# A one-core transformer layer: q and k projected with 512-column products, and narrower low products in LoRA

### Which function is being tuned?

```python
x = x + fake_quant(layernorm(x)) @ fake_quant(ctx)      # x: 2 x 128 x 2048
qkv = layernorm(x) @ attn_qkvw + attn_qkvb              # 2048 x 6144, fp32
x = x + softmax_attention(qkv, heads=32, hd=64) @ attn_ow + attn_ob
y = layernorm(x)
logits = y @ W_router.T                                 # 8 experts, the top 2 of them
h = einsum("nd,erd->ner", y, A)                         # rank 16 each
out = x + y @ W_base.T + b_base + expert_sum(h * combine, B) * 2
```

### What does the change do?

`xT_hi` and `xT_lo` become two halves of one array, side by side for each k-tile. A q or k product with `w_hi` now takes both at once as 512 moving columns, into one bank for each tile: the left half of the bank collects the products with x's high part, the right half those with its low part. The products with `w_lo` (256 columns, into the left half) come behind all the high ones of the piece. A piece of q or k is now two tiles by eight k-tiles instead of four tiles by four k-tiles, loaded in two halves by rows of 256 columns; the first pair of tiles uses SET_A and the second SET_B, for q and for k alike. ScalarE stores the left half with the bias, VectorE adds the right half, and TensorE waits for `qk_stored` pair by pair. All weight pieces are loaded by two issues each. In LoRA the product with x's low part has 136 columns in place of 272. The start-up (first q and k chunk) follows the same order of pairs.

```diff
@@ -60,8 +60,9 @@
 
 
         x = sb("x", [P, B, D])
-        xT_hi = sb("xT_hi", [P, KT, B * T], f32r)
-        xT_lo = sb("xT_lo", [P, KT, B * T], f32r)
+
+        xT = sb("xT", [P, KT, 2, B * T], f32r)
+        xT_hi, xT_lo = xT[:, :, 0, :], xT[:, :, 1, :]
         attT_hi = sb("attT_hi", [P, KT, B * T], f32r)
         attT_lo = sb("attT_lo", [P, KT, B * T], f32r)
         raw = sb("raw", [P, PIECES, PIECE])
+
+            def straight_piece(source, c, j):
+                width = source.shape[-1] // 2
+                for h in range(2):
+                    part = slice(h * width, (h + 1) * width)
+                    sp.dma_start(raw[:, j, part], source[c, j, :, part]).then_inc(weights_in[j], 16)
+
             def weight_piece(source, c, w, j):
 
                 sp.wait_ge(w_ready, (w - 1) * PIECES + j + 1)
-                width = source.shape[-1]
-                sp.dma_start(raw[:, j, 0:width], source[c, j, :, :]).then_inc(weights_in[j], 16)
-
-            for j in range(PIECES):
-                sp.dma_start(raw[:, j, :], qkv_pieces[0, j, :, :]).then_inc(weights_in[j], 16)
-            with sp.Fori(1, OW0) as c:
+                straight_piece(source, c, j)
+
+            for j in range(PIECES):
+                straight_piece(qkv_pieces, 0, j)
+
+            def halves_piece(c, w, i):
+
+                pair, half = i // 2, i % 2
+                sp.wait_ge(w_ready, (w - 1) * PIECES + i + 1)
+                for h in range(2):
+                    source = qkv_pieces[c, 2 * half + h, :, :].rearrange("p (k n) -> p k n", k=KP)
+                    sp.dma_start(raw[:, i, h * PIECE // 2:(h + 1) * PIECE // 2].rearrange("p (k n) -> p k n", k=KP),
+                                 source[:, :, pair * COLS // 2:(pair + 1) * COLS // 2]).then_inc(weights_in[i], 16)
+
+            for c in (1, 2):
+                for i in range(PIECES):
+                    halves_piece(c, c, i)
+            with sp.Fori(1, GROUPS) as g:
+                for c in range(2):
+                    for i in range(PIECES):
+                        halves_piece(3 * g + c, 3 * g + c, i)
                 for j in range(PIECES):
-                    weight_piece(qkv_pieces, c, c, j)
+                    weight_piece(qkv_pieces, 3 * g + 2, 3 * g + 2, j)
...
-            def store_tile(which, g, t):
-
-                dst, first = (qT, SET_A) if which == 0 else (kT, SET_B)
-                return act.activation(dst[:, t, :], ps[:, first + t // 2, 256 * (t % 2):256 * (t % 2) + 256],
-                                      ACT.Identity, bias=qk_bias[:, bass.ds(which * KT + g * TILES + t, 1)])
-
-            def store_qk(which, g, w, guard=None):
-                act.wait_ge(w_used, PIECES * (w + 1))
+            def store_part(which, g, w, pair, guard=None):
+
+                act.wait_ge(w_used, PIECES * w + 2 * pair + 2)
                 if guard is not None:
                     act.wait_ge(*guard)
-                for t in range(TILES):
-                    ins = store_tile(which, g, t)
-                ins.then_inc(qk_stored, 1)
+                dst, bank = (kT if which else qT), (SET_B if pair else SET_A)
+                for i in range(2):
+                    t = 2 * pair + i
+                    ins = act.activation(dst[:, t, :], ps[:, bank + i, 0:COLS // 2], ACT.Identity,
+                                         bias=qk_bias[:, bass.ds(which * KT + g * TILES + t, 1)])
+                ins.then_inc(qk_part, 1)
 
...
@@ -461,6 +478,9 @@
                 copy_probsT(g, 1)
                 exps(g, 2)
                 exps(g, 3)
+                if store:
+
+                    store_part(0, g + 1, w, 0, (scored, 4 * (g + 1)))
                 split_next(w, 2)
                 att_round(g, 0)
                 copy_probsT(g, 2)
@@ -468,15 +488,16 @@
 
             with act.Fori(1, GROUPS) as g:
                 wq = 3 * g
-                attention_1(g - 1, wq)
-                store_qk(0, g, wq, (scored, 4 * g))
+                attention_1(g - 1, wq, store=True)
+                store_part(0, g, wq, 1)
                 split_next(wq, 3)
                 copy_probsT(g - 1, 3)
                 split_next(wq + 1, 0)
                 att_round(g - 1, 1)
                 split_next(wq + 1, 1)
+                store_part(1, g, wq + 1, 0)
                 split_next(wq + 1, 2)
-                store_qk(1, g, wq + 1)
+                store_part(1, g, wq + 1, 1)
                 split_next(wq + 1, 3)
                 for j in range(PIECES):
                     split_next(wq + 2, j)
+            def store_pair(which, g, pair):
+
+                count = 4 * g + 2 * which + pair + 1
+                dve.wait_ge(qk_part, count)
+                part = (kT if which else qT)[:, 2 * pair:2 * pair + 2, :]
+                bank = SET_B if pair else SET_A
+                dve.tensor_tensor(part, part, ps[:, bank:bank + 2, COLS // 2:COLS], ALU.add).then_inc(qk_stored, 1)
+
...
@@ -756,17 +785,23 @@
                 maxima(g, 3)
                 divide_by_sums(g, 2)
                 divide_by_sums(g, 3)
+                if store:
+                    store_pair(0, g + 1, 0)
                 split(w + 1, 2)
                 att_rest(g, 0)
 
             with dve.Fori(1, GROUPS) as g:
                 wq = 3 * g
-                attention_1(g - 1, wq)
+                attention_1(g - 1, wq, store=True)
+                store_pair(0, g, 1)
                 split(wq + 1, 3)
                 split(wq + 2, 0)
                 att_rest(g - 1, 1)
-                for j in range(1, PIECES):
-                    split(wq + 2, j)
+                store_pair(1, g, 0)
+                split(wq + 2, 1)
+                split(wq + 2, 2)
+                store_pair(1, g, 1)
+                split(wq + 2, 3)
                 for j in range(PIECES - 1):
                     split(wq + 3, j)
                 store_v(g, wq + 2, SET_A)
@@ -964,39 +999,45 @@
                     piece_ready(w, j)
                     tokens_piece(lhs_hi, lhs_lo, j, bank, range(B)).then_inc(w_used, 1)
 
-            def features_product(j, k, t, bank):
-
-                kt = j * KP + k
-                cols = slice(k * COLS + t * P, k * COLS + (t + 1) * P)
-                for n, (wp, a) in enumerate(((w_hi, xT_hi), (w_hi, xT_lo), (w_lo, xT_hi))):
-
-                    ins = pe.matmul(ps[:, bank + t // 2, 256 * (t % 2):256 * (t % 2) + 256],
-                                    wp[:, j, cols], a[:, kt, :], start=kt == 0 and n == 0 and t % 2 == 0,
-                                    stop=kt == KT - 1 and n == 2, skip_group_check=True)
+            def features_high(i, t):
+
+
+                pair, half = i // 2, i % 2
+                for k in range(KT // 2):
+                    kt = half * KT // 2 + k
+                    cols = slice((2 * k + t) * P, (2 * k + t + 1) * P)
+                    pe.matmul(ps[:, (SET_B if pair else SET_A) + t, :], w_hi[:, i, cols],
+                              xT[:, kt, :, :].rearrange("p a n -> p (a n)"),
+                              start=kt == 0, stop=False, skip_group_check=True)
+
+            def features_low(i, t):
+
+                pair, half = i // 2, i % 2
+                for k in range(KT // 2):
+                    kt = half * KT // 2 + k
+                    cols = slice((2 * k + t) * P, (2 * k + t + 1) * P)
+                    ins = pe.matmul(ps[:, (SET_B if pair else SET_A) + t, 0:B * T], w_lo[:, i, cols],
+                                    xT_hi[:, kt, :], start=False, stop=kt == KT - 1, skip_group_check=True)
                 return ins
 
-            def features_piece(w, j, bank):
-
-                piece_ready(w, j)
-                for k in range(KP):
-                    for t in range(TILES):
-                        ins = features_product(j, k, t, bank)
-                ins.then_inc(w_used, 1)
-
-            def features_pair(pair, j, bank):
-
-                for k in range(KP):
-                    for t in (2 * pair, 2 * pair + 1):
-                        ins = features_product(j, k, t, bank)
-                return ins
-
-            def features_first(w, bank, g):
-
+            def features_piece(w, i):
+
+                pe.wait_ge(w_hi_ready, PIECES * w + i + 1)
+                features_high(i, 0)
+                features_high(i, 1)
+                piece_ready(w, i)
+                features_low(i, 0)
+                features_low(i, 1).then_inc(w_used, 1)
+
+            def features_first(w, g):
+
+                pe.wait_ge(w_hi_ready, PIECES * w + 1)
+                for t in range(B):
+                    pe.wait_ge(v_stored, B * (g - 1) + t + 1)
+                    features_high(0, t)
                 piece_ready(w, 0)
-                for pair in range(B):
-                    pe.wait_ge(v_stored, B * (g - 1) + pair + 1)
-                    ins = features_pair(pair, 0, bank)
-                ins.then_inc(w_used, 1)
+                features_low(0, 0)
+                features_low(0, 1).then_inc(w_used, 1)
 
 
 
```

(81 more changed lines are left out.)

### Where does the old version spend its time?

How to read it: one execution, slowest core, us unless ns; L and a number is a source line. 1 busy time by engine, 2 the same in 40 slices (tenths; PEclk the granted TensorE clock), 3 DMA queues, 4 the chain that set the end, 5 groups by cost and what they waited for, 6 DMA issues and landing times.

```text
span 592.5 us, 8560 instructions
## 1 busy us (share of the span) xinstructions
PE 557.1 (94%) x3450; PEld 468.5 (79%) x3450; DVE 326.5 (55%) x412; ACT 268.8 (45%) x329; POOL 40.1 (7%) x32
## 2 busy tenths in 40 slices
PE   0698788999999999999999999999999999999997
PEld 0244335899999998999989999888888888988886
DVE  4485577754766334663346643466185587497430
ACT  2696456433365443654436543355063263542310
POOL 5000000003400000000000000000000000019000
PEclk9999999999999999999999999999999999999999
DMA  8999998984653454534545445474247411867310
GB/s 331 422 419 423 421 420 331 342 335 175 242 185 143 155 201 164 192 142 149 197 159 202 142 146 186 168 279 143 71 173 302 164 39 38 307 261 252 103 37 35
DMA packets 19033, 127.32 MB, mean 215 GB/s; under 512 B 2368, under 2 KB 2368, under 8 KB 3904
## 3 DMA queue, kind: packets, MB, share of 16 engines
q1 hardware_dynamic: 18432, 122.78, 55.4%
q0 software_dynamic: 576, 4.19, 2.0%
HBM read 124.86 MB, written 2.10 MB: 214 GB/s over the span
## 4 chain that ended last, share of the span: by engine, by line
PE 87%; DMA 9%; DVE 1%; ACT 1%; SPq 1%; issue 0%; DVEq 0%
PE ps L954 44%; PE ps L973 31%; DMA ctx_raw<-ctx_pieces 5%; PE ps L899 5%; DMA raw<-qkv_pieces 4%; PE ps L1037 1%; PE ps L1060 1%; PE ps L1148 1%; PE ps L1047 1%; PE ps L913 1%; PE ps L1162 1%; DVE rows L595 1%; SPq L211 0%; DVE x L877 0%; ACT soft L318 0%; ACT w_hi L386 0%
## 5 line engine op out<-in xcount | busy, mean ns | idle before, releaser
L685 DVE TENSOR_TENSOR w_lo<-raw,w_hi 128x2048 fp32r<-128x2048 f32 x80 | 189.0, 2370 | 166.7 <-ACT w_hi L386 164.8
L386 ACT ACTIVATE w_hi<-raw 128x2048 fp32r<-128x2048 f32 (+1 forms) x84 | 155.9, 1859 | 192.6 <-PE ps L954 116.3
L973 PE MATMUL ps<-xT_hi,w_hi 128*128 128x256 f32 x512 | 146.5, 286 | 0.0
L973 PE MATMUL ps<-xT_lo,w_hi 128*128 128x256 f32 x512 | 144.8, 283 | 0.0
L973 PE MATMUL ps<-xT_hi,w_lo 128*128 128x256 f32 x512 | 144.8, 283 | 0.0
L954 PE MATMUL ps<-w_hi,xT_hi 128*128 128x512 f32 x256 | 100.4, 392 | 2.0 <-ACT w_hi L386 1.9
L954 PE MATMUL ps<-w_hi,xT_lo 128*128 128x512 f32 x256 | 99.7, 389 | 0.0
L973 PEld LDWEIGHTS ps<-xT_hi,w_hi 128*128 128x128 f32 x512 | 98.1, 192 | 1.3 <-issue 0.5
L973 PEld LDWEIGHTS ps<-xT_lo,w_hi 128*128 128x128 f32 x512 | 98.2, 192 | 0.0
L973 PEld LDWEIGHTS ps<-xT_hi,w_lo 128*128 128x128 f32 x512 | 98.2, 192 | 0.0
L954 PE MATMUL ps<-w_lo,xT_hi 128*128 128x512 f32 x256 | 97.7, 389 | 0.0
(11 more groups left out here) (115 smaller groups left out, 458.0 us busy)
## 6 DMA issues: line engine op xcount, KB each, us to landing
raw<-qkv_pieces SPq DMA_DIRECT2D x48, 1024.0 KB, 4.8
ctx_raw<-ctx_pieces SPq DMA_DIRECT2D x32, 1024.0 KB, 17.6
raw<-ow_pieces SPq DMA_DIRECT2D x16, 1024.0 KB, 4.8
raw<-base_pieces SPq DMA_DIRECT2D x16, 1024.0 KB, 4.9
x<-x_in SPq DMA_DIRECT2D x2, 1024.0 KB, 10.3
out<-x SPq DMA_DIRECT2D x8, 256.0 KB, 4.4
raw<-aw_pieces SPq DMA_DIRECT2D x4, 272.0 KB, 2.8
rows<-v_bias_in POOLq DMA_DIRECT2D x1, 1024.0 KB, 8.8
```

The lines of the kernel that those rows point to most:

```text
L386: act.activation(dst, src, ACT.Copy).then_inc(w_hi_ready, 1)
L685: dve.tensor_tensor(dst, src, hi, ALU.subtract).then_inc(w_ready, 1)
L973: ins = pe.matmul(ps[:, bank + t // 2, 256 * (t % 2):256 * (t % 2) + 256], wp[:, j, cols], a[:, kt, :], start=kt == 0 and n == 0 and t % 2 ...
```

### How long did it take before?

| | |
|---|---|
| time, median of 3 runs | 594.02 us (593.95 to 594.37) |
| profiled execution, own time / span | 594.28 us / 592.5 us |
| PE busy | 557.1 us (94%), 3450 products |
| DVE busy | 326.5 us (55%) |
| ACT busy | 268.8 us (45%) |
| chain by engine | PE 87%, DMA 9%, DVE 1%, ACT 1% |
| in the chain: L954 (tokens) / L973 (q and k) | 44% / 31% |
| loaded and stored | 127.32 MB, mean 215 GB/s |

### What happened to the run time?

Change in run time: -0.94%.

| | before | after |
|---|---|---|
| time, median of 4 runs each on one chip | 594.19 us (593.95 to 594.70) | 588.83 us (588.22 to 589.12) |
| profiled execution, span | 592.5 us | 587.3 us |
| PE busy, products | 557.1 us, 3450 | 550.8 us, 2938 |
| DVE busy | 326.5 us | 337.1 us |
| packets of the transfers | 19,033 | 55,704 |

The ratio is 0.9906, with a 95% interval of 0.9894 to 0.9918: the changed kernel is 5.4 us faster.

What follows compares the result with a forecast made beforehand. The prediction took TensorE to bound every stage the change touches. Its sum was 594.0 - 7.2 (products) + 0.9 (LoRA) + 0.7 (exposed store) = 588.4 us, leaning to 588.0, range 584.5 to 591.5 us.

Steps and rivals of the forecast that it cites:

- Two narrow products against one wide one: q and k products: 1,024 narrow high-part products become 512 wide ones, 14 ns saved each, 7.2 us less.
- LoRA: LoRA's 64 products, 32 of them with halved columns: 0.9 us more, taken at about even chances between two cases.
- time by columns: LoRA's 32 products with halved columns: if time follows columns, the stage saves 1.8 us.
- a narrow product at twice the price: LoRA's narrowed products: should one cost twice a 272-column product, the stage takes 4.0 us more.
- The added stores: Sixteen VectorE additions out of PSUM: only the last k pair before the first scores is exposed, 0.7 us more.
- The loads by 1 KB rows: Weight loads become 1 KB rows: expected hidden, with DMA share 0.69 in the first q/k stage, 0.43 later.
- the strongest way to a slower kernel: First q/k stage: 1 KB rows double DMA time per byte, stretching it about 17 us, to some 605 us.
- the lean from 588.4 to 588.0: Whole kernel: the terms summed to 588.4 us, but the prediction leaned to 588.0 us.

### Why was the prediction right?

It said 588.0 us, in a range of 584.5 to 591.5 us, and faster; 588.83 us was measured, against 594.19 us before. The main cause of the 5.4 us is that 1,024 products of 256 columns became 512 products of 512 columns, since a product costs some 12 ns beside its columns (whether the product itself or its weight load takes them, the runs don't separate). With the 512 wide products cut in two again and everything else of the change kept, the kernel took 594.47 us, and the whole gain was gone.

**Two narrow products against one wide one: right in kind, too large.** The prediction took a saving of 14 ns for each two narrow products made one, 7.2 us in all for 512 of them. The stages gave 1.56 us before the first scores and 1.4 us in each of three groups, 5.8 us together, or 11.3 ns each time. This is the mis-sized term. The 14 ns came from a mean of 120.0 and 121.3 ns for the narrow product and 227.0 ns for the wide one. The 121.3 ns was the mean of 144 products, and held 0.2 us for the change from `attend` to the projection's products. That happens as often after the change as before: behind the scores or `attend`, the 16 wide products of a piece take 3.85 to 3.89 us instead of 3.65. And a wide product here took 228.1 ns on average. With 120.0 and 228.1 the same sum gives 11.9 ns and 6.1 us. The last 0.3 us are missing in the groups, where a piece between attention's products gained 0.17 us (5.75 to 5.58) and one in the first stage 0.20; why, the runs don't say.

**What the prediction did not see: the order matters once the widths differ.** It priced products by width alone. With each wide product followed at once by its 256-column product, the kernel took 591.23 us, 2.4 us more, and a wide and a narrow product together cost 353 ns instead of 348. With two wide products and then two narrow ones it took 588.98 us, the changed kernel's time. With equal widths the order was worth nothing: 120.0 ns alternating, 119.7 ns in runs. Had the change been written in that order, the sum of 588.4 us would have been 2.8 us too low. The range would still have held it, without a reason for it. Why strict alternation costs 5 ns for each wide and narrow product, the runs don't say.

**LoRA: the sign was wrong.** The prediction weighed a gain of 1.8 us (time by columns) against a loss of 4.0 us (a narrow product at twice the price), and took a loss of 0.9 us. The stage went from 8.05 to 7.52 us, a gain of 0.5 us. Neither case came true. A 272-column and a 136-column product took 235 ns together; with 126 ns for the wide one, as before, that leaves 109 ns for the narrow one. With 64 columns instead of 136 the stage took 7.49 us, so the narrow products stand at a floor: the weight loads, one for each product, start no closer than some 109 ns in both kernels. The +0.9 us was a mean of two cases, neither of which had a row for it. A row that pointed to it was in the prediction, f32 transposes of 128 columns at 109 ns each, but it did not go into the sum.

**The added stores: right.** The prediction expected one exposed addition, 0.7 us, before the first scores. The gap there grew from 1.03 to 1.64 us, and with the additions left out it was 0.91 us. That kernel took 588.09 us, and a group of heads 73.11 us instead of 73.12, so the other additions are hidden.

**The loads by 1 KB rows: right.** They were expected to stay hidden, and the strongest way to a slower kernel was that they double the DMA engines' time per byte, with some 605 us. The DMA share of the first stage rose from 0.69 to 0.77 only, at 257 instead of 251 GB/s: 9% more time for each byte. With rows of 4 KB instead of 1 KB (the same bytes in another order, so that q and k get the wrong weights) the kernel took 588.91 us.

So the total was closer than its terms, and that was luck. The gain of the products was overstated by 1.4 us, LoRA was put 1.4 us too high (0.9 us of loss for 0.5 us of gain), and the two cancelled. The remaining 0.8 us, from 588.0 to 588.83, are the lean from 588.4 to 588.0, a kernel before that measured 594.19 instead of 594.0 us, a first q and k stage that began 0.29 us later, and small differences in the rest. What was not luck is the direction and most of the size: the products' term was the largest by far, 7.2 us for the measured 5.8.

### What carries over to other kernels?

Where two products share their stationary operand, one product of 512 moving columns is cheaper than two of 256, here by 11 to 12 ns; multiply the difference by the number of pairs, and take the prices from long undisturbed rows of the chain. If wide and narrow products are mixed, put at least two of a kind behind one another. Where each product brings its own f32 weights of 128 rows by 128 columns, cutting its moving columns below some 230 saves nothing (an estimate from this kernel's rows: there 13 ns plus the columns' time falls under 109 ns). There the number of products is what to cut.

### What did the runs show of the hardware?

- An fp32r product whose weights change each time took 228 ns with 512 columns, 120 ns with 256, 126 ns with 272, and 109 ns with 136 (what is left of 235 ns for a 272- and a 136-column product); 64 columns gave the same stage time as 136, 7.49 for 7.52 us. At the granted clock of 1.00 (2.4 GHz) the columns alone would be 213, 107, 113 and 57 ns, one column a cycle being an estimate from the 107 ns between the 512- and 256-column prices.
- The Trainium skill, "TensorE: Matmul & The Clock Gate", section "Back-to-back issue gap", gives N / 2.4 + 2.5 ns for an isolated product, 216 and 109 ns for 512 and 256 columns, and about 131 ns for a 512-column product in a sustained stream. The rows here are sustained streams and have 228 and 120 ns; neither figure fits them, and the measurement decides. Whether the surplus over the columns' time belongs to the fp32r product or to its weight load wasn't separated: in every run each product has a load of its own.
- In runs of full weight loads (128 x 128, f32) one came every 109 ns at best, under products of 128, 136 and 64 columns alike. Half-sized ones (64 rows, or 64 columns) came in twos, 7 ns apart, and two every 109 to 112 ns.
- Strict alternation of 512- and 256-column products cost 353 ns a pair, two of a kind in turn 348 ns. The starts in the trace put the loss on the wide product: 236.6 ns to the next start instead of 228, while the narrow one took 116.6 instead of 120.
